# Third x bank, scores one step later, and the exp of the decay sums taken in the prologue

## The chip, the cores and the metric

The kernel runs on all 8 cores of one Trainium2 chip (trn2). Each core computes 64 of the 512 tokens (2 sequences of 256) and needs the 192 tokens ahead of its own for the scan; cores exchange nothing. The metric is device time in microseconds, of the slowest core, median over runs.

## What is computed

A decoder layer on x (2 x 256 x 512, fp32) with post-layernorm, in three parts. The first is a Mamba2 block and takes most of the time:

```python
proj = hidden @ in_proj_w.T                       # 8192 gate, 8192 x, 2 x 1024 B and C, 128 dt
xBC  = silu(conv1d(xBC, taps=4) + conv_b)
cs   = cumsum(dt * A)                             # per head, 128 heads of 64 channels
scores = einsum(C, B) * exp(cs[l] - cs[s]) (l >= s)
Y    = scores @ (x * dt) + exp(cs[l]) * C @ state + x * D
yg   = Y * silu(gate); out = rmsnorm_by_group(yg) * norm_w @ out_proj_w.T
```

Then cross attention on a context of 512 rows, and a feed-forward part with 4-bit weights. Each part is added to x and layer-normalised.

## The kernel before

**Tiling.** The 8192 x channels are 64 tiles of 128 channels (two heads each). Four tiles are a quad (8 heads), eight tiles a group (one B/C group, one norm group). `prologue` projects B, C and dt and computes cs; `main` is a loop of software-pipelined steps p = 0 to 85, 64 with a projection and 22 to drain, written out on each engine in its own order; `at(p, lag, every)` says which tile, quad or group an operation of step p belongs to. After it come attention and feed-forward, which the change does not touch.

**One tile through the loop.** SP loads its weights (`w_main`, 512 KB, ring of 5). ACT rounds the x half to `w_hi` (`halve`, L1032), POOL makes `w_lo` (`low`, L1423). PE multiplies: `project_x` (L815), 12 matmuls, into one of two banks `x_bank`, and must find the taps of tile n-2 done. ACT applies the first conv tap (`first_tap`, L1037), DVE the other three (L118), one step later. ACT applies silu (`silu_x`, L1054). PE transposes the tile into one bank `bank_tr` (L847), DVE multiplies it by dt (`weigh`, L1170), PE multiplies it by the scores (`scan`, L862) into `bank_y`.

**Per quad.** SP loads `cs_rows` from DRAM, broadcast to all partitions (`load_decays`, L761), into `csb`, which is `m_off`. DVE subtracts (`exponents`, L1179), POOL masks (`hide_future`, L1429), ACT takes the exp of both `m_own` and `m_off` (`decays`, L1058 and L1060), DVE multiplies both by C B (`scores_off`, L1189, `scores_own`, L1184). After the scan DVE adds the skip (`add_skip`, L1196, into `y1`) and gates (`gate_y`, L1204); ACT squares. The gate projection of a quad uses one of two banks `g_bank` (L111, L840, L1065, L1070). exp and silu are in different tables of ACT, so the exps of two quads are taken next to each other once per group, between two table loads.

**Per group.** POOL sums squares, PE reduces (`sum_squares`), DVE `mean`, POOL `root`, DVE `diagonal` (L1216), PE `spread_rstd`, DVE `normalize` and `weigh_channels` (L1221, L1226). Output projections (L885) run 22 steps behind. From step 35 on DVE also does `zero_points` every fourth step, and from step 14 on a dequantisation of the down weights every eighth (L1249, L1256).

**What orders the work.** Engines take their instructions in program order; a semaphore wait holds all that stands behind it. `reach(eng, sem, value)` waits unless the value is zero or less. In DVE's loop (L1277 on) a step is: add_skip, weigh, tap 1, gate_y, tap 2, exponents or scores, normalize, diagonal, tap 3, weigh_channels, mean, the rest.

## Time and profile before

| | us |
|---|---|
| median of 3 runs | 414.85 (413.92 lowest, 1780.26 highest) |
| the profiled execution | 413.4 |
| its span, slowest core (4) | 411.6 |
| spans of all cores | 405.7 to 411.6 |

The profile is of one execution, and the slowest core is shown. Some 2 us of its time lie outside the span. Times below count from the span's start; an instruction's length includes what it is held while it already started. The loop runs from about 65 to 326 us.

### The profile page before, as it was taken

The page shows a single profiled execution, that of the slowest core. Times are in us where ns is not written, and L with a number is a line of the kernel's source. Part 1 is how long each engine was busy: PE and PEld are TensorE (multiplying, and loading weights), DVE is VectorE, ACT ScalarE, POOL GpSimd, SP SyncE. Part 2 cuts the span into 40 slices and gives each one's busy share as a digit, 9 for nine tenths or more (in the row PEclk, how much of TensorE's full clock was granted, in tenths as well). Part 3 has the DMA queues.
Part 4 walks back from the last instruction along what each step waited for, and adds up shares of the span by engine and source line. Part 5 has one row for each costly group of instructions (what it writes and reads, how often), then busy time and mean ns, then how long its engine had stood idle before and what let it go on. Part 6 is the DMA issues. An engine that isn't in the chain of part 4 may idle for free.

```text
span 411.6 us, 8323 instructions; the slowest of 8 cores (405.7 to 411.6 us)
## 1 busy us (share of the span) xinstructions
PE 356.0 (86%) x2849; PEld 262.6 (64%) x2849; DVE 317.9 (77%) x751; ACT 220.8 (54%) x491; POOL 133.1 (32%) x129
## 2 busy tenths in 40 slices
PE   8898887887997997996996987998789889999993
PEld 4795566776786675874774775666563435776760
DVE  2671788898997897989998898898897398585443
ACT  4861648759667567676657458348440056152110
POOL 0430365444563453453542454245211000100000
PEclk9989999899998998999997899799699899999997
DMA  7998938487499996698696489195139100000000
GB/s 207 318 294 227 256 76 292 168 257 228 122 274 294 264 268 255 158 322 233 166 281 231 125 264 300 36 290 191 53 108 312 42 2 1 2 0 2 1 0 13
DMA packets 26824, 71.30 MB, mean 173 GB/s; under 512 B 3888, under 2 KB 4020, under 8 KB 26140
## 3 DMA queue, kind: packets, MB, share of 16 engines
q1 hardware_dynamic: 26784, 70.79, 57.5%
q8 instruction: 23, 0.38, 0.4%
q14 instruction: 17, 0.14, 0.1%
HBM read 70.61 MB, written 0.16 MB: 172 GB/s over the span
## 4 chain that ended last, share of the span: by engine, by line
DVE 27%; issue 26%; PE 25%; ACT 5%; POOL 0%; DVEq 0%; POOLq 0%; ACTq 0%
DVE v L118 9%; PE bank L885 5%; DVE m_m_own L1184 4%; PE bank L102 4%; PE bank L104 3%; PE bank L103 3%; DVE m_nib_dn L1238 3%; ACT L1058 2%; PE bank L862 2%; DVE m_x_dt L1170 2%; PE bank L931 2%; DVE zs_gu L1241 2%; PE bank L957 1%; ACT csb L1060 1%; DVE raw_w L1327 1%
## 5 line engine op out<-in xcount | busy, mean ns | idle before, releaser
L1423 POOL TENSOR_TENSOR w_lo<-raw_w,w_hi 128x512 fp32r<-128x512 f32 x61 | 82.8, 1357 | 125.6 <-ACT w_hi L1032 125.6
L102 PE MATMUL bank<-x_hi,w_hi 128*128 128x260 f32 x256 | 81.6, 319 | 24.2 <-DVE v L118 22.4
L118 DVE SCALAR_TENSOR_TENSOR v<-bank,first,v 128x256 f32<-128x256 f32 x192 | 91.5, 477 | 2.8
L102 PEld LDWEIGHTS bank<-x_hi,w_hi 128*128 128x128 f32 x256 | 50.5, 197 | 41.4 <-issue 33.8
L104 PE MATMUL bank<-x_hi,w_lo 128*128 128x260 f32 x256 | 74.8, 292 | 0.0
L103 PE MATMUL bank<-x_lo,w_hi 128*128 128x260 f32 x256 | 74.6, 291 | 0.0
L1037 ACT ACTIVATE v<-bank,first 128x256 f32<-128x256 f32 x62 | 34.9, 562 | 48.7 <-PE bank L104 48.2
L103 PEld LDWEIGHTS bank<-x_lo,w_hi 128*128 128x128 f32 x256 | 50.8, 198 | 0.2
L104 PEld LDWEIGHTS bank<-x_hi,w_lo 128*128 128x128 f32 x256 | 50.6, 198 | 0.0
L1054 ACT ACTIVATE m_xs<-v 128x256 f32<-128x256 f32 x64 | 26.5, 414 | 33.9 <-DVE v L118 33.9
L1032 ACT ACTIVATE w_hi<-raw_w 128x512 fp32r<-128x512 f32 x61 | 37.6, 616 | 0.4 <-PEq L164 0.4
L111 PE MATMUL bank<-raw_w,late 128*64 128x128 f32 x512 | 33.8, 273 | 1.1 <-PEq L164 1.1
L1393 DVE SCALAR_TENSOR_TENSOR csb<-bank,late,csb 128x64 f32<-128x64 f32 (+1 forms) x88 | 19.6, 276 | 19.2 <-ACT csb L1148 19.1
L885 PE MATMUL bank<-m_raw_o,m_yw 128*64 128x512 f32 x108 | 33.2, 680 | 0.0
L1170 DVE TENSOR_TENSOR m_x_dt<-bank,w_tok 128x256 f32<-128x256 f32 x64 | 26.4, 412 | 7.0 <-PE bank L848 7.0
L111 PEld LDWEIGHTS bank<-raw_w,late 128*64 128x64 f32 x512 | 27.7, 137 | 1.6 <-issue 1.5
L1189 DVE TENSOR_TENSOR csb<-csb,cb 128x512 f32<-128x512 f32 x16 | 18.6, 1164 | 12.6 <-ACT csb L1060 12.6
L847 PE MATMUL bank<-first,m_xs 128*128 128x128 f32 x64 | 18.6, 290 | 10.8 <-DVE m_x_dt L1170 10.8
L1459 POOL TENSOR_TENSOR m_rln<-m_var,first 64x1 f32<-64x1 f32 x3 | 1.6, 542 | 71.1 <-DVE m_var L1317 71.1
L862 PE MATMUL bank<-m_m_own,m_x_dt 128*64 128x64 f32 x256 | 22.5, 253 | 0.0
L1148 ACT ACTIVATE csb<-bank 128x64 f32<-128x64 f32 (+1 forms) x22 | 4.9, 222 | 32.0 <-PE bank L1015 31.3
L1047 ACT ACTIVATE m_xd<-m_xs,late 128x64 f32<-128x64 f32 x64 | 21.4, 335 | 0.0
(232 smaller groups left out, 744.5 us busy)
## 6 DMA issues: line engine op xcount, KB each, us to landing
raw_w<-in_w_main SPq DMA_DIRECT2D x64, 512.0 KB, 6.4
m_raw_o<-in_w_out SPq DMA_DIRECT2D x54, 256.0 KB, 6.0
raw_w<-in_w_pair SPq DMA_DIRECT2D x8, 512.0 KB, 9.8
csb<-cs_rows SPq DMA_DIRECT2D x16, 256.0 KB, 6.5
m_w_dn<-in_q_dn SPq DMA_DIRECT2D x10, 256.0 KB, 6.1
raw_w<-in_w_out SPq DMA_DIRECT2D x5, 512.0 KB, 8.8
q_gu<-in_q_gu SPq DMA_DIRECT2D x4, 344.0 KB, 9.4
p_wk<-in_wk_t SPq DMA_DIRECT2D x1, 1024.0 KB, 15.3
```

Of the source, the lines that this page charges most:

```text
L102: nc.tensor.matmul(out, w_hi, x_hi, start=first, stop=False)
L103: nc.tensor.matmul(out, w_hi, x_lo, start=False, stop=False)
L104: return nc.tensor.matmul(out, w_lo, x_hi, start=False, stop=last)
L111: ins = nc.tensor.matmul(out[n * OWN:n * OWN + OWN, :], x_own[:, kt, :], w[:, kt * P:kt * P + P], start=(kt == 0), stop=(kt == KT - 1), sk ...
L118: return nc.vector.scalar_tensor_tensor(out=v[:, 0:n], in0=pre[:, PAD - lag:PAD - lag + n], scalar=conv_w[:, col, TAPS - 1 - lag:TAPS - la ...
L862: ins = nc.tensor.matmul(bank_y[hs, o:o + OWN], x_dt[:, n % 3, s, hs], m[:, q % CS_RING, 2 * t + u, :], start=(s == 0), stop=(s == 1), ski ...
L885: nc.tensor.matmul(bank_acc[half:half + OWN, :], yw[:, g % 2, t, :], raw_out(n), start=(n < 2), stop=(n >= TILES - 2), skip_group_check=Tr ...
L1032: nc.scalar.activation(w_hi[:, n % HALVES, :], raw_w[:, slot(n), HID:], ACT.Copy).then_inc(S["w_hi"], 1)
L1037: nc.scalar.activation(v[:, n % 3, :], x_bank[n % 2][:, PAD:COLS], ACT.Identity, bias=K["conv_b"][:, n:n + 1], scale=K["conv_w"][:, n, TAP ...
L1054: nc.scalar.activation(xs[:, n % 3, :], v[:, n % 3, :], ACT.Silu).then_inc(S["silu"], 1)
L1170: nc.vector.tensor_tensor(x_dt[:, n % 3].rearrange("p s (u c) -> p s u c", u=2), bank_tr[:, 0:2 * P].rearrange("p (s u c) -> p s u c", s=2 ...
L1423: nc.gpsimd.tensor_tensor(w_lo[:, n % HALVES, :], raw_w[:, slot(n), HID:], w_hi[:, n % HALVES, :].bitcast(F32), ALU.subtract).then_inc(S[" ...
```

## The change

1. `x_bank` has three banks (0, 1, 3), `project_x(n)` waits for the taps of tile n-3 instead of n-2. `xs` has four buffers instead of three.
2. The gate stages of all quads share bank 2; the copies of one quad wait for those of the one before. `bank_y` holds two quads in its halves, so the scan of a quad waits for the `add_skip` before the last. `add_skip` writes straight into `yg`, and `gate_y` works in place; `y1` is gone.
3. The prologue takes exp of cs once on ACT (128 x 64) and stores it as `ecs_rows`; SP waits for that between its loads. `load_decays` makes two broadcast loads, cs into `m_own` and exp(cs) into `m_off`. The exp of `m_off` in the loop (L1060) is gone.
4. Transposes, scan, scores, `weigh`, `add_skip`, squares and the norm chain of a group come one step later.
5. On DVE `weigh` stands behind tap 1, `gate_y` and `normalize` between tap 2 and tap 3, and `diagonal`, `weigh_channels`, `mean`, exponents and scores behind tap 3. On ACT, in the step of the second exp, the first tap stands ahead of the halve.

```diff
--- before.py
+++ after.py
-W_RING, O_RING, HALVES, CS_RING = 5, 6, 3, 4
+W_RING, O_RING, HALVES, CS_RING, X_BANKS, XS_RING = 5, 6, 3, 4, 3, 4
...
+    ecs = sb("ecs", [P, OWN])
...
+            sp.wait_ge(S["dt_a"], 4)
+            sp.dma_start(dram["ecs_rows"], ecs[:]).then_inc(S["rows_out"], 16)
...
-            sp.wait_ge(S["rows_out"], 16)
+            sp.wait_ge(S["rows_out"], 32)
             for q in range(2):
-                sp.dma_start(K["csb"][:, q, :, :].rearrange("p h t -> p (h t)"),
-                             dram["cs_rows"][QH * q:QH * q + QH].rearrange("h t -> (h t)").partition_broadcast(P))\
-                    .then_inc(K["ld_cs"][q], 16)
+                for to, src in ((K["m_own"], "cs_rows"), (K["m_off"], "ecs_rows")):
+                    sp.dma_start(to[:, q, :, :].rearrange("p h t -> p (h t)"),
+                                 dram[src][QH * q:QH * q + QH].rearrange("h t -> (h t)").partition_broadcast(P))\
+                        .then_inc(K["ld_cs"][q], 16)
...
+                    nc.scalar.activation(ecs[:], cs[:, COLS - OWN:], ACT.Exp)
...
-    xs = sb("xs", [P, 3, SEQ])
+    xs = sb("xs", [P, XS_RING, SEQ])
     x_dt = sb("x_dt", [P, 3, 2, P])
-    m_own, m_off = sb("m_own", [P, CS_RING, QH, OWN]), K["csb"]
+    m_own, m_off = K["m_own"], K["m_off"]
...
-    y1, yg = sb("y1", [P, QUAD, OWN]), sb("yg", [P, 2, PER_GROUP, OWN])
+    yg = sb("yg", [P, 2, PER_GROUP, OWN])
...
-    x_bank, g_bank, bank_tr, bank_y, bank_acc, bank_r = banks[0:2], banks[2:4], banks[4], banks[5], banks[6], banks[7]
+    x_bank, g_bank = (banks[0], banks[1], banks[3]), banks[2]
+    bank_tr, bank_y, bank_acc, bank_r = banks[4:8]
...
             def load_decays(q):
                 reach(sp, S["scan"], QUAD * (q - CS_RING + 1))
-                sp.dma_start(m_off[:, q % CS_RING, :, :].rearrange("p h t -> p (h t)"),
-                             dram["cs_rows"][QH * q:QH * q + QH].rearrange("h t -> (h t)").partition_broadcast(P))\
-                    .then_inc(ld_cs[q % CS_RING], 16)
+                for to, src in ((m_own, "cs_rows"), (m_off, "ecs_rows")):
+                    sp.dma_start(to[:, q % CS_RING, :, :].rearrange("p h t -> p (h t)"),
+                                 dram[src][QH * q:QH * q + QH].rearrange("h t -> (h t)").partition_broadcast(P))\
+                        .then_inc(ld_cs[q % CS_RING], 16)
...
-                reach(pe, S["tap"], 3 * (n - 1))
+                reach(pe, S["tap"], 3 * (n - X_BANKS + 1))
...
-                    reach(pe, S["gate"], q - 1)
-                gate_pair(nc, g_bank[q % 2][:, pair * P:pair * P + P], [raw_w[:, slot(m), 0:HID] for m in (n, n + 1)],
...
+                reach(pe, S["gate"], q)
...
-                    reach(pe, S["y1"], q)
-                o = t * OWN
+                    reach(pe, S["y1"], q - 1)
+                o = (q % 2 * QUAD + t) * OWN
...
-                if at(p, 3) is not None:
-                    transpose_x(p - 3)
-                if at(p, 5) is not None:
-                    scan(p - 5)
+                if at(p, 4) is not None:
+                    transpose_x(p - 4)
+                if at(p, 6) is not None:
+                    scan(p - 6)
...
-                if at(p, 16, PER_GROUP) is not None:
-                    sum_squares(at(p, 16, PER_GROUP))
-                if at(p, 18, PER_GROUP) is not None:
-                    spread_rstd(at(p, 18, PER_GROUP))
+                if at(p, 17, PER_GROUP) is not None:
+                    sum_squares(at(p, 17, PER_GROUP))
+                if at(p, 19, PER_GROUP) is not None:
+                    spread_rstd(at(p, 19, PER_GROUP))
...
             def silu_x(n):
                 act.wait_ge(S["tap"], 3 * n + 3)
-                reach(act, S["tr"], n - 2)
-                reach(act, S["xd"], n - 2)
-                nc.scalar.activation(xs[:, n % 3, :], v[:, n % 3, :], ACT.Silu).then_inc(S["silu"], 1)
+                reach(act, S["tr"], n - XS_RING + 1)
+                reach(act, S["xd"], n - XS_RING + 1)
+                nc.scalar.activation(xs[:, n % XS_RING, :], v[:, n % 3, :], ACT.Silu).then_inc(S["silu"], 1)
...
             def decays(q):
                 act.wait_ge(S["mask"], q + 1)
                 nc.scalar.activation(m_own[:, q % CS_RING], m_own[:, q % CS_RING], ACT.Exp).then_inc(S["e_own"], 1)
-                act.wait_ge(ld_cs[q % CS_RING], 16 * (q // CS_RING + 1))
-                nc.scalar.activation(m_off[:, q % CS_RING], m_off[:, q % CS_RING], ACT.Exp).then_inc(S["e_off"], 1)
...
+                if at(p, 3, PER_GROUP) is not None:
+                    first_tap(p)
...
-                if at(p, 10, QUAD) is not None:
-                    square(at(p, 10, QUAD))
-                if at(p, 0) is not None and p >= AHEAD:
+                if at(p, 11, QUAD) is not None:
+                    square(at(p, 11, QUAD))
+                if at(p, 0) is not None and p >= AHEAD and p % PER_GROUP != 3:
                     first_tap(p)
...
             def exponents(q):
-                dve.wait_ge(ld_cs[q % CS_RING], 16 * (q // CS_RING + 1))
-                reach(dve, S["scan"], QUAD * (q - CS_RING + 1))
-                nc.vector.tensor_tensor(m_own[:, q % CS_RING], m_off[:, q % CS_RING],
+                dve.wait_ge(ld_cs[q % CS_RING], 32 * (q // CS_RING + 1))
+                nc.vector.tensor_tensor(m_own[:, q % CS_RING], m_own[:, q % CS_RING],
...
-                dve.wait_ge(S["e_off"], q + 1)
+                dve.wait_ge(ld_cs[q % CS_RING], 32 * (q // CS_RING + 1))
...
-                reach(dve, S["yg"], q)
-                nc.vector.tensor_tensor(y1[:], bank_y[:, 0:QUAD * OWN].rearrange("p (a t) -> p a t", a=QUAD),
+                reach(dve, S["yr"], q // 2 - 1)
+                nc.vector.tensor_tensor(yg[:, q // 2 % 2, (q % 2) * QUAD:(q % 2) * QUAD + QUAD, :],
+                                        bank_y[:, q % 2 * QUAD * OWN:(q % 2 + 1) * QUAD * OWN].rearrange("p (a t) -> p a t", a=QUAD),
                                         xd[:, q % 2], ALU.add).then_inc(S["y1"], 1)
...
             def gate_y(q):
                 dve.wait_ge(S["y1"], q + 1)
                 dve.wait_ge(S["gate"], q + 1)
-                reach(dve, S["yr"], q // 2 - 1)
-                half = slice((q % 2) * QUAD, (q % 2) * QUAD + QUAD)
-                nc.vector.tensor_tensor(yg[:, q // 2 % 2, half, :], y1[:], gate[:, q % 2], ALU.mult).then_inc(S["yg"], 1)
+                y = yg[:, q // 2 % 2, (q % 2) * QUAD:(q % 2) * QUAD + QUAD, :]
+                nc.vector.tensor_tensor(y, y, gate[:, q % 2], ALU.mult).then_inc(S["yg"], 1)
 
...
-                if at(p, 9, QUAD) is not None:
-                    add_skip(at(p, 9, QUAD))
-                if at(p, 4) is not None:
-                    weigh(p - 4)
+                if at(p, 10, QUAD) is not None:
+                    add_skip(at(p, 10, QUAD))
                 if at(p, 1) is not None and p - 1 >= TAPPED:
                     tap(p - 1, 1)
-                if at(p, 9, QUAD) is not None:
-                    gate_y(at(p, 9, QUAD))
+                if at(p, 5) is not None:
+                    weigh(p - 5)
                 if at(p, 1) is not None and p - 1 >= TAPPED:
                     tap(p - 1, 2)
+                if at(p, 10, QUAD) is not None:
+                    gate_y(at(p, 10, QUAD))
+                if at(p, 20, PER_GROUP) is not None:
+                    normalize(at(p, 20, PER_GROUP))
+                if at(p, 1) is not None and p - 1 >= TAPPED:
+                    tap(p - 1, 3)
+                if at(p, 19, PER_GROUP) is not None:
+                    diagonal(at(p, 19, PER_GROUP))
+                if at(p, 20, PER_GROUP) is not None:
+                    weigh_channels(at(p, 20, PER_GROUP))
+                if at(p, 18, PER_GROUP) is not None:
+                    mean(at(p, 18, PER_GROUP))
                 for n in range(2):
                     if at(p, n, PER_GROUP) is not None:
                         exponents(2 * at(p, n, PER_GROUP) + n)
-                    if at(p, 3 + 3 * n, PER_GROUP) is not None:
-                        scores_off(2 * at(p, 3 + 3 * n, PER_GROUP) + n)
-                        scores_own(2 * at(p, 3 + 3 * n, PER_GROUP) + n)
-                if at(p, 19, PER_GROUP) is not None:
-                    normalize(at(p, 19, PER_GROUP))
-                if at(p, 18, PER_GROUP) is not None:
-                    diagonal(at(p, 18, PER_GROUP))
-                if at(p, 1) is not None and p - 1 >= TAPPED:
-                    tap(p - 1, 3)
-                if at(p, 19, PER_GROUP) is not None:
-                    weigh_channels(at(p, 19, PER_GROUP))
-                if at(p, 17, PER_GROUP) is not None:
-                    mean(at(p, 17, PER_GROUP))
+                    if at(p, 4 + 3 * n, PER_GROUP) is not None:
+                        scores_off(2 * at(p, 4 + 3 * n, PER_GROUP) + n)
+                        scores_own(2 * at(p, 4 + 3 * n, PER_GROUP) + n)
...
-                if at(p, 15, PER_GROUP) is not None:
-                    add_squares(at(p, 15, PER_GROUP))
-                if at(p, 17, PER_GROUP) is not None:
-                    root(at(p, 17, PER_GROUP))
+                if at(p, 16, PER_GROUP) is not None:
+                    add_squares(at(p, 16, PER_GROUP))
+                if at(p, 18, PER_GROUP) is not None:
+                    root(at(p, 18, PER_GROUP))
```

DVE, a step of the loop with scores and normalisation (step 27 before, 28 after); L118 is a conv tap, L1170 (L1178 after) `weigh`, L1189 and L1184 (L1196 and L1191) the scores, L1221 and L1226 (L1228 and L1233) the normalisation. Before:

```order
L1170 TENSOR_TENSOR m_x_dt<-bank,w_tok 128x256
L118 SCALAR_TENSOR_TENSOR v<-bank,first,v 128x256 x2
L1189 TENSOR_TENSOR csb<-csb,cb 128x512
L1184 TENSOR_TENSOR m_m_own<-m_m_own,cb 128x512
L1221 TENSOR_TENSOR m_yw<-m_yg,bank 128x512
L118 SCALAR_TENSOR_TENSOR v<-bank,first,v 128x256
L1226 TENSOR_TENSOR m_yw<-m_yw,late 128x512
L1170 TENSOR_TENSOR m_x_dt<-bank,w_tok 128x256
L118 SCALAR_TENSOR_TENSOR v<-bank,first,v 128x256 x3
```

After:

```order
L118 SCALAR_TENSOR_TENSOR v<-bank,first,v 128x256
L1178 TENSOR_TENSOR m_x_dt<-bank,w_tok 128x256
L118 SCALAR_TENSOR_TENSOR v<-bank,first,v 128x256
L1228 TENSOR_TENSOR m_yw<-m_yg,bank 128x512
L118 SCALAR_TENSOR_TENSOR v<-bank,first,v 128x256
L1233 TENSOR_TENSOR m_yw<-m_yw,late 128x512
L1196 TENSOR_TENSOR m_off<-m_off,cb 128x512
L1191 TENSOR_TENSOR m_own<-m_own,cb 128x512
L118 SCALAR_TENSOR_TENSOR v<-bank,first,v 128x256
L1178 TENSOR_TENSOR m_x_dt<-bank,w_tok 128x256
L118 SCALAR_TENSOR_TENSOR v<-bank,first,v 128x256 x2
```

The scores moved from between the second and the third tap to behind the third, with only `weigh_channels` ahead of them, and `weigh` from ahead of the first tap to behind it.

ACT, the steps with the exps; L1037 (L1045) is the first tap, L1054 (L1062) silu, L1032 (L1040) halve, L1047 (L1055) the skip product, L1077 (L1083) the square. Before:

```order
L1054 ACTIVATE m_xs<-v 128x256
L1058 ACT_TABLE_LOAD
L1058 ACTIVATE m_m_own<-m_m_own 128x512
L1060 ACTIVATE csb<-csb 128x512
L1032 ACTIVATE w_hi<-raw_w 128x512
L1047 ACTIVATE m_xd<-m_xs,late 128x64
L1037 ACTIVATE v<-bank,first 128x256
L1058 ACTIVATE m_m_own<-m_m_own 128x512
L1060 ACTIVATE csb<-csb 128x512
L1054 ACT_TABLE_LOAD
L1054 ACTIVATE m_xs<-v 128x256
L1032 ACTIVATE w_hi<-raw_w 128x512
```

After:

```order
L1062 ACTIVATE m_xs<-v 128x256
L1066 ACT_TABLE_LOAD
L1066 ACTIVATE m_own<-m_own 128x512
L1045 ACTIVATE v<-bank,first 128x256
L1040 ACTIVATE w_hi<-raw_w 128x512
L1055 ACTIVATE m_xd<-m_xs,late 128x64
L1083 ACTIVATE m_sq<-m_yg 128x256
L1066 ACTIVATE m_own<-m_own 128x512
L1062 ACT_TABLE_LOAD
L1062 ACTIVATE m_xs<-v 128x256
L1040 ACTIVATE w_hi<-raw_w 128x512
```

The two exps of `csb` are gone, a first tap stands directly behind the first exp, and the square of a quad now falls into the stretch between the exps.

## Rows read from the trace of the kernel before

**Rows 1.** The page, busy time by engine, and PE's granted clock in 40 slices
```profile
PE 356.0 (86%) x2849; PEld 262.6 (64%) x2849; DVE 317.9 (77%) x751; ACT 220.8 (54%) x491; POOL 133.1 (32%) x129
...
PEclk9989999899998998999997899799699899999997
```

**Rows 2.** Loop stretches: length; PE, PEld, DVE, ACT, POOL busy; clock; DMA share; GB/s
```profile
68.59:95.37 26.78, 22.36 (x226) 19.84 (x225) 23.65 (x43) 19.85 (x43) 13.75 (x12) 0.94 0.67 214
95.37:122.35 26.98, 22.95 (x254) 20.16 (x253) 24.92 (x49) 20.06 (x45) 14.93 (x14) 1.00 0.72 206
122.35:153.16 30.81, 28.01 (x263) 21.64 (x261) 26.38 (x49) 20.03 (x45) 13.37 (x13) 0.94 0.97 272
153.16:182.80 29.64, 27.57 (x269) 21.41 (x267) 25.96 (x49) 20.25 (x44) 13.81 (x13) 0.94 0.76 240
182.80:214.67 31.87, 26.81 (x270) 20.85 (x268) 29.60 (x57) 20.37 (x45) 14.56 (x13) 1.00 0.83 236
214.67:248.57 33.90, 28.98 (x270) 22.14 (x268) 30.77 (x57) 20.36 (x45) 14.34 (x13) 0.90 0.67 209
248.57:282.58 34.01, 28.87 (x270) 22.02 (x268) 30.79 (x57) 20.37 (x45) 14.35 (x13) 0.90 0.68 215
282.58:304.00 21.42, 17.51 (x149) 13.34 (x147) 18.27 (x34) 12.06 (x26) 5.70 (x5) 0.84 0.19 59
```

**Rows 3.** Waits of PE and DVE, loop (66 to 305 us): total, times, longest
```profile
PE bank L102 <- DVE v L118: 22.4, 17, 3.1
PE bank L847 <- DVE m_x_dt L1170: 9.6, 7, 1.8
...
DVE csb L1189 <- ACT csb L1060: 12.6, 8, 1.7
```

**Rows 4.** DVE by line in the loop: busy us, mean ns, idle before
```profile
L1184 DVE TENSOR_TENSOR m_m_own<-m_m_own,cb 128x512 f32<-128x512 f32 x16 | 19.7, 1229 | 0.0
L1179 DVE TENSOR_TENSOR m_m_own<-csb,k_tok 128x512 f32<-128x512 f32 x15 | 18.7, 1246 | 0.0
L1189 DVE TENSOR_TENSOR csb<-csb,cb 128x512 f32<-128x512 f32 x16 | 18.6, 1164 | 12.6 <-ACT csb L1060 12.6
L1204 DVE TENSOR_TENSOR m_yg<-m_y,m_gate 128x256 f32<-128x256 f32 x14 | 10.8, 770 | 0.0
...
L1216 DVE TENSOR_SCALAR m_diag<-first,m_rstd 64x64 f32<-64x64 f32 x6 | 7.0, 1160 | 0.0
```

**Rows 5.** Timeline of one exp episode: start, length, engine, line, [idle before]
```profile
182.80 1.28 ACT L1058 ACT_TABLE_LOAD   x1
...
185.28 0.69 DVE L1189 TENSOR_TENSOR csb<-csb,cb 128x512 f32<-128x512 f32 x1 [1.70 <-ACT csb L1060]
185.85 1.27 POOL L1423 TENSOR_TENSOR w_lo<-raw_w,w_hi 128x512 fp32r<-128x512 f32 x1 [3.34 <-ACT w_hi L1032]
185.89 1.78 DVE L1184 TENSOR_TENSOR m_m_own<-m_m_own,cb 128x512 f32<-128x512 f32 x1
...
188.81 0.36 PE L102 MATMUL bank<-x_hi,w_hi 128*128 128x260 f32 x1 [1.92 <-DVE v L118]
```

**Rows 6.** Timeline of two steps without a gap on PE
```profile
197.07 0.47 PE L102 MATMUL bank<-x_hi,w_hi 128*128 128x260 f32 x1
...
201.40 1.52 DVE L118 SCALAR_TENSOR_TENSOR v<-bank,first,v 128x256 f32<-128x256 f32 x3
...
203.59 0.37 PE L102 MATMUL bank<-x_hi,w_hi 128*128 128x260 f32 x1
...
203.96 1.42 POOL L1423 TENSOR_TENSOR w_lo<-raw_w,w_hi 128x512 fp32r<-128x512 f32 x1 [0.45 <-ACT w_hi L1032]
```

**Rows 7.** Ten microseconds of the loop with the DMA engines full (columns as Rows 2)
```profile
180.00:190.00 10.00, 8.08 (x78) 6.48 (x79) 8.19 (x14) 9.49 (x20) 3.60 (x5) 1.00 1.01 235
```

**Rows 8.** Timeline of the prologue: the store of cs and the decay exp
```profile
18.02 0.33 SPq L186 DMA_DIRECT2D cs_rows<-p_cs  x1
...
18.08 0.46 ACT L410 ACTIVATE p_decay<-p_cs 128x192 f32<-128x192 f32 x1
```

25 lines of the change are left out of this document (14 added, 11 removed).

## The prediction

> **What bounds the kernel now.** I read the page's engine shares first, then the main loop in stretches of eight steps, then the waits, then one timeline. The page shows two engines close together: PE 86% and DVE 77% of the span [rows 1]. The eight stretches [rows 2] start where ACT loads its exp table, once per eight steps (the last one is the rest of the loop); they sum to 235.4 us of 411.6, so the loop is where the change can act. There DVE is busy 210.4 us and PE 203.1 us. In the last three full stretches DVE is the fuller one (29.60 of 31.87, 30.77 of 33.90, 30.79 of 34.01), while PE has some 5 us idle in each. In the third and fourth PE is at 28.01 of 30.81 and 27.57 of 29.64 and DVE has air.
>
> The waits of the loop [rows 3] tell how the two hold each other up. PE waits 22.4 us for conv taps before an x projection (two banks, so projection n waits for tap 3 of tile n-2) and 9.6 us for `weigh` before a transpose. Together 32.0 us, which is nearly all of PE's idle time (235.4 less 203.1 is 32.3). DVE waits 12.6 us, in 8 pieces, for the exp of `csb`.
>
> The timeline of one exp episode [rows 5] shows the knot: table load at 182.80 (1.28 us), exps, DVE idle 1.70 us until `scores_off` can start at 185.28, and tap 3, which stands behind the scores on DVE, comes late; PE idles 1.92 us before its projection at 188.81.
>
> The same rows show a second cost. `scores_own` starts at 185.89 and takes 1.78 us; the multiply of the same size at 185.28 takes 0.69. POOL's `low` ran from 185.85 for 1.27 us, so to 187.12, and 187.12 plus about 0.6 is where the DVE instruction ends. So a DVE instruction that reads two SBUF tensors and meets `low` waits for its end. Over the loop [rows 4] the 16 + 15 + 16 scores and exponents take 19.7 + 18.7 + 18.6 = 57.0 us; at 0.69 they would take 32.4. So 24.6 us, some 3.1 per stretch, are such waits. `diag` takes 1.16 us for 64x64 elements for the same reason.
>
> **The change part by part.**
>
> *Third x bank.* Projection n now waits for tap 3 of tile n-3. The 22.4 us of PE waits lose their cause. What is late next: PE's transposes still need `weigh` of the same step, now placed behind tap 1, so PE can't run more than about a step ahead of DVE. The gain is therefore not 22.4, but what the fuller engine of each stretch leaves.
>
> *exp of cs in the prologue.* ACT loses 16 exps, and DVE no longer waits for them: 12.6 us of DVE waits go. The 16 other exps and the table loads remain. They stand now as silu, table load, exp, first tap, halve, skip, square, exp, table load, silu: an estimate of 5.7 us between the two silus (two loads at 1.28 [rows 5], the other eight at 0.3 to 0.5 us each), where a step of the loop is some 3.3 us. The first tap behind this run is needed by DVE three steps after the first silu, so I cost the excess at nothing in the late stretches and at 1 us in the first two, whose steps are shorter; bounds 0 and 2.4 us per stretch.
>
> *Scores, exponents and diag behind tap 3, scores a step later.* POOL's `low` follows ACT's halve, which follows silu, which follows tap 3: it starts 1.04 us after tap 3 ends (three taps from 201.40 for 1.52 us, `low` at 203.96) and holds for 1.3 to 1.4 [rows 6]. Before, the scores stood between tap 2 and tap 3 of the next step, in that stretch of time. Now they start at tap 3's end. A pair takes 0.6 + 0.6: the second starts at 0.6, before `low`, and goes free. Where `weigh_channels` stands ahead of them (one step in eight) the second one starts at 1.2 and meets `low`: about 1.1 us back. `diag` goes free (0.9 per stretch back). The zero-point instructions still meet `low`. `gate_y`, now behind tap 2, can meet it more often: mean 770 ns now [rows 4], free about 420, bounds 0 to 1.3 us for each of two per stretch; I take 0.7 per stretch in all. Net: 3.1 + 0.9 - 1.1 - 0.7 = 2.2 us of DVE time per stretch; bounds 0 and 4.
>
> *scan and add_skip share bank_y by halves; both gate stages share one bank.* PE now may write a bank while DVE (`add_skip`) or ACT (`silu_gate`) reads its other half. No row of before shows that. Bounds: nothing, and, if PE stood still for each read, 32 reads of about 0.4 us, 13 us. I take nothing: ACT and DVE use different banks at full speed next to PE in every row, and most reads won't coincide. The Trainium skill (PSUM — Partial Sum Buffer, section on bank collisions) says that the hardware neither arbitrates nor stalls there, but raises an error; by it the price is zero.
>
> *Second broadcast load per quad.* 14 more loads of 256 KB in the loop (3.7 MB), issued by SP beside the old ones, and 2 more in the prologue, which land in a gap before the loop. The seven full stretches moved 48.7 MB (rates by lengths, rows 2); they'd move 52.4. The third stretch has the DMA engines at 0.97 already, so I give it no gain at all. At the length forecast below the need is 52.4 MB / 196 us = 267 GB/s, while rows with the engines full show 272 (the third stretch) and 235 GB/s [rows 7]. So this is near a bound, and the reason for the first rival below. The Trainium skill (DMA: Bandwidth & Descriptors, Specifications) gives some 358 GB/s of HBM per core; by that there would be ample room and the third stretch too would shorten by some 2 us. The rows at a full share are lower, and I go by them.
>
> *Prologue.* SP must wait for the decay exp before the second small store: `cs_rows` went out at 18.02, the exp that it waits for ends at 18.54 [rows 8]; with the new 128x64 exp ahead of it, SP is held some 0.9 us, and the weight loads behind it are issued that much later. They took 10 to 15 us to land, a full queue; I cost it at nothing, 0.9 us if not.
>
> *Drain.* Everything behind the scan is one step later: the last sum of squares, its mean, root, diag and spread stand behind one more pair of out projections. I take +1 us, bounds 0 and 2.
>
> **The sum**, stretch by stretch: the fuller of PE's busy time and DVE's less 2.2 us, plus 1 us of waits that remain because steps are uneven (2 in the first two, for ACT) [rows 2].
> First: PE 22.36 + 2 = 24.4 (was 26.8). Second: 22.95 + 2 = 25.0 (27.0). Third: kept at 30.8 by DMA. Fourth: PE 27.57 + 1 = 28.6 (29.6). Fifth: DVE 27.4 + 1 = 28.4 (31.9). Sixth: 28.6, but PE 28.98 is fuller at the clock it had, so near 29.6 with 0.6 to spare (33.9). Seventh: 29.6 (34.0). Rest: 19.8 (21.4). Sum 216.2, that is 19.2 less. PE's own pace allows it: two steps from 197.07 to 203.59 without a gap are 3.26 us each [rows 6], 26.1 for eight.
> No gain from the clock is in this. PE's granted clock is 0.90 in the sixth and seventh stretch and 0.84 in the last, which is 20% of the sixth at 1.2 instead of 2.4 GHz, and there it fell after PE's idle time in the exp episode. If it stays up, up to some 5 us more.
> The profiled execution took 413.4 us: 413.4 - 19.2 + 1 = 395.2. The median shown is 414.85 (the lowest 413.92), 0.3% above it, so I say 396.
>
> **The rivals.**
> *DMA becomes the bound (slower).* The place is the wait of `halve` for its weight tile; an idle PE then also loses clock. It speaks for this that the third stretch is at 0.97 and one row has 235 GB/s at a full share; against, that no engine waited for a DMA in the loop, even in that stretch. At 235 GB/s the 52.4 MB take 223 us against 214 now: 413.4 + 9 = 422 us. It decides below 245 GB/s (214 us); for slower by 2% the rate must be under 236.
> *Collisions with `low` only change place.* If POOL meets `gate_y`, the zero points and the second score as often as it met the old order, DVE keeps its 29.60, 30.77 and 30.79: stretches of 30.6, 31.8, 31.8, and 0.3 and 0.9 more in the first two. Gain 11.4, less 1: 403 us. For it: `low` runs once per step wherever the rest stands, a third of the time.
> *No change.* The waits on taps turn into waits on `weigh` of the same length, because the bank of transposes stays single and `weigh` stands 0.4 us later. For it: DVE is the fuller engine late in the loop. Against: DVE's own 12.6 us of waits go in any case. 408 to 414, say 411 us.
>
> **How the numbers follow.** Forecast 0.64 (388 to 402), collisions move 0.17, no change 0.13, DMA 0.06. A measurement of this kernel tells about 2% from no change, 8.3 us. The forecast and most of the second (0.13) are faster by more: 0.77. Within 2%: 0.04 + 0.13 + 0.01 = 0.18. Slower: 0.05. The range: upward to 411, which takes in the second rival and part of the third; downward PE's 32 us of idle time all gone and a few more from the clock would be 380; I go to 385.
>
> **What would show it.** Right: no wait of DVE for ACT before `scores_off`; PE's waits on `v` gone and those on `m_x_dt` above 9.6 but under 20 us; scores and exponents near 0.7 to 0.9 us in the mean instead of 1.2; the third stretch the least changed; the first and fifth to seventh shorter by 2 to 5 us. Wrong: ACT or PE waiting for `raw_w` loads (then DMA), or DVE's busy time in the loop still near 210 us (then collisions), or PE's waits on `weigh` near 30 us.

## The result, and the profile after

| | median us | runs | ratio to before, 95% interval |
|---|---|---|---|
| before | 415.26 | 413.92 to 415.67 | |
| changed | 419.36 | 418.98 to 426.85 | 1.0107 (1.008 to 1.0135) |

(One run of 1780.26 us of the kernel before is left out of its range; the median of the four counts it.) The ratio leaves out the slow run of 426.85 us, in which cores 4 to 7 were granted a clock of 0.89 to 0.91, against 0.94 to 0.96 in the others. The change cost 1.1%: clear of the noise, as the interval lies above 1, but less than 2%. I had said 396 us, and 419 lies outside the range. The profiled execution took 418.98 us, the span of its slowest core (5) 417.2. The spans of the cores now go from 391.2 (core 0) to 417.2; before they went from 405.7 to 411.6.

The page of the changed kernel, core 5, the same two lines as [rows 1] and the line on DMA (busy tenths of the DMA engines in 40 slices):

```profile
PE 362.6 (87%) x2849; PEld 266.8 (64%) x2849; DVE 286.9 (69%) x751; ACT 209.4 (50%) x476; POOL 132.5 (32%) x129
...
PEclk9998999698998996989989988998989699999998
DMA  8999987658889999999888889799467000000000
```

DVE went down by 31 us and ACT by 11, as meant. PE has hardly become fuller (87% instead of 86%). The eight stretches, columns as [rows 2]:

```profile
68.26:97.43 29.17, 22.30 (x198) 19.44 (x198) 20.34 (x43) 17.85 (x41) 11.12 (x9) 0.88 0.67 207
97.43:125.75 28.32, 23.95 (x244) 20.73 (x243) 19.84 (x46) 18.63 (x42) 13.86 (x13) 0.92 0.83 213
125.75:161.73 35.98, 29.30 (x264) 21.95 (x262) 23.19 (x49) 18.74 (x42) 14.05 (x14) 0.93 0.95 241
161.73:194.23 32.50, 30.41 (x274) 24.13 (x273) 21.90 (x49) 18.52 (x42) 14.42 (x14) 0.89 0.98 260
194.23:225.98 31.75, 27.25 (x264) 21.46 (x263) 26.84 (x57) 18.89 (x42) 15.46 (x16) 0.95 0.91 247
225.98:258.19 32.21, 29.08 (x269) 22.56 (x267) 26.38 (x57) 18.65 (x42) 14.44 (x14) 0.89 0.84 236
258.19:289.87 31.68, 28.11 (x271) 21.57 (x267) 25.61 (x57) 18.85 (x42) 13.72 (x12) 0.95 0.92 232
289.87:311.00 21.13, 18.95 (x175) 13.67 (x171) 18.38 (x44) 13.59 (x31) 6.31 (x7) 0.94 0.53 168
```

Read the last two columns: the DMA engines are at 0.83 to 0.98 from the second to the seventh stretch and move 213 to 260 GB/s. Before, only the third (0.97, 272 GB/s) and the fifth (0.83, 236 GB/s) were at 0.83 or more. DVE is at 26 of 32 us where it was at 30 of 34. Before, `halve` waited for no weight load in the loop on any of the eight cores. Now the waits of the loop (60 to 310 us) name the new bound:

```profile
ACT w_hi L1040 <- DMA raw_w<-in_w_main: 56.4, 23, 5.9
DVE v L118 <- ACT v L1045: 34.7, 24, 4.6
PE bank L855 <- DVE m_x_dt L1178: 30.3, 17, 3.2
...
DVE m_own L1186 <- DMA m_off<-ecs_rows: 18.5, 8, 4.5
```

`halve` waits 56.4 us for weights (22.7 on core 0, the least of the eight), and the first taps and `weigh` are late behind it. Two old waits are gone: DVE's 12.6 us for the exp, and PE's 22.4 for taps. What is left in front of a projection is one wait of 2.7 us for POOL's `low`. DVE by line in the loop, beside [rows 4]:

```profile
L1191 DVE TENSOR_TENSOR m_own<-m_own,cb 128x512 f32<-128x512 f32 x16 | 14.2, 884 | 0.0
L1196 DVE TENSOR_TENSOR m_off<-m_off,cb 128x512 f32<-128x512 f32 x16 | 13.3, 834 | 0.0
L1186 DVE TENSOR_TENSOR m_own<-m_own,k_tok 128x512 f32<-128x512 f32 x16 | 12.3, 767 | 18.9 <-DMA m_off<-ecs_rows 18.5 <-PEq L165 0.4
```

The two scores and the exponents took 57.0 us before and take 39.8 now (14.2 + 13.3 + 12.3). And the loads from 60 to 310 us, with the median time from issue to landing in the last column, before:

```profile
raw_w<-in_w_main SPq DMA_DIRECT2D x58, 512.0 KB, 6.1
...
csb<-cs_rows SPq DMA_DIRECT2D x14, 256.0 KB, 6.3
```

and in the changed kernel:

```profile
raw_w<-in_w_main SPq DMA_DIRECT2D x57, 512.0 KB, 13.2
...
m_own<-cs_rows SPq DMA_DIRECT2D x14, 256.0 KB, 9.6
m_off<-ecs_rows SPq DMA_DIRECT2D x14, 256.0 KB, 14.5
```

An x weight tile takes twice as long to land. So the time went to the loads. The experiments ask why (the whole program loads 4 MB more, on 71), and what the other parts of the change are worth once the loads are out of the way.

### The profile page after: what moved, and what is told of

It is laid out like the page before. It is cut to its first block, busy times and chain, and to the rows that moved or that the text cites. A ratio compares the mean times of both kernels' runs of the same rounds, so it can differ in the third digit from the quotient of the medians.

```text
span 417.2 us, 8326 instructions; the slowest of 8 cores (391.2 to 417.2 us)
## 1 busy us (share of the span) xinstructions
PE 362.6 (87%) x2849; PEld 266.8 (64%) x2849; DVE 286.9 (69%) x751; ACT 209.4 (50%) x476; POOL 132.5 (32%) x129
## 3 DMA queue, kind: packets, MB, share of 16 engines
q1 hardware_dynamic: 29232, 75.02, 66.4%
## 4 chain that ended last, share of the span: by engine, by line
PE 33%; DMA 27%; issue 17%; DVE 12%; ACT 6%; SPq 3%; POOL 0%; POOLq 0%; ACTq 0%; DVEq 0%
DMA raw_w<-in_w_main 14%; DMA m_off<-ecs_rows 12%; PE bank L893 5%; PE bank L102 4%; PE bank L111 3%; PE bank L103 3%; PE bank L104 3%; PE bank L870 3%; PE bank L292 2%; DVE v L118 2%; PE bank L939 2%; PE bank L235 2%; DVE m_nib_dn L1245 2%; PE bank L855 2%; DMA raw_w<-in_w_pair 1%
## 5 line engine op out<-in xcount | busy, mean ns | idle before, releaser
L118 DVE SCALAR_TENSOR_TENSOR v<-bank,first,v 128x256 f32<-128x256 f32 x192 | 91.5, 477 | 36.8 <-ACT v L1045 34.7
L102 PE MATMUL bank<-x_hi,w_hi 128*128 128x260 f32 x256 | 83.8, 327 | 3.4 <-POOL w_lo L1430 2.7
L103 PE MATMUL bank<-x_lo,w_hi 128*128 128x260 f32 x256 | 76.2, 298 | 0.0
L102 PEld LDWEIGHTS bank<-x_hi,w_hi 128*128 128x128 f32 x256 | 52.0, 203 | 24.9 <-issue 14.9
L1040 ACT ACTIVATE w_hi<-raw_w 128x512 fp32r<-128x512 f32 x61 | 38.0, 624 | 57.0 <-DMA raw_w<-in_w_main 56.4
L103 PEld LDWEIGHTS bank<-x_lo,w_hi 128*128 128x128 f32 x256 | 52.3, 204 | 0.2
L104 PEld LDWEIGHTS bank<-x_hi,w_lo 128*128 128x128 f32 x256 | 52.3, 204 | 0.0
L1045 ACT ACTIVATE v<-bank,first 128x256 f32<-128x256 f32 x62 | 34.5, 557 | 28.9 <-PE bank L104 28.8
L855 PE MATMUL bank<-first,m_xs 128*128 128x128 f32 x64 | 19.2, 300 | 30.4 <-DVE m_x_dt L1178 30.3
L111 PE MATMUL bank<-raw_w,late 128*64 128x128 f32 x512 | 35.5, 282 | 2.2 <-PEq L165 1.3
L1062 ACT ACTIVATE m_xs<-v 128x256 f32<-128x256 f32 x64 | 26.3, 411 | 14.3 <-DVE v L118 14.1
L855 PEld LDWEIGHTS bank<-first,m_xs 128*128 128x128 f32 x64 | 9.3, 145 | 37.4 <-issue 24.0
L1400 DVE SCALAR_TENSOR_TENSOR m_off<-bank,late,m_off 128x64 f32<-128x64 f32 (+1 forms) x88 | 19.6, 276 | 19.0 <-ACT m_off L1156 18.9
L1178 DVE TENSOR_TENSOR m_x_dt<-bank,w_tok 128x256 f32<-128x256 f32 x64 | 26.3, 411 | 1.3 <-PE bank L856 1.3
L1186 DVE TENSOR_TENSOR m_own<-m_own,k_tok 128x512 f32<-128x512 f32 x16 | 12.3, 767 | 18.9 <-DMA m_off<-ecs_rows 18.5
L870 PE MATMUL bank<-m_own,m_x_dt 128*64 128x64 f32 x256 | 22.6, 253 | 0.0
L1055 ACT ACTIVATE m_xd<-m_xs,late 128x64 f32<-128x64 f32 x64 | 21.4, 336 | 0.0
## 6 DMA issues: line engine op xcount, KB each, us to landing
raw_w<-in_w_main SPq DMA_DIRECT2D x64, 512.0 KB, 12.6
m_off<-ecs_rows SPq DMA_DIRECT2D x16, 256.0 KB, 14.5
```

The lines of the kernel that those rows point to most:

```text
L102: nc.tensor.matmul(out, w_hi, x_hi, start=first, stop=False)
L103: nc.tensor.matmul(out, w_hi, x_lo, start=False, stop=False)
L104: return nc.tensor.matmul(out, w_lo, x_hi, start=False, stop=last)
L111: ins = nc.tensor.matmul(out[n * OWN:n * OWN + OWN, :], x_own[:, kt, :], w[:, kt * P:kt * P + P], start=(kt == 0), stop=(kt == KT - 1), sk ...
L118: return nc.vector.scalar_tensor_tensor(out=v[:, 0:n], in0=pre[:, PAD - lag:PAD - lag + n], scalar=conv_w[:, col, TAPS - 1 - lag:TAPS - la ...
L855: nc.tensor.transpose(bank_tr[:, 0:P], xs[:, n % XS_RING, P:], K["ident"][:])
```

## The experiments

Each kernel ran beside the kernel before on the same chip, 413.8 to 415.4 us; kernels are compared by their ratio to it.

### First four: is it the second load, and its bytes?

**e1_exp_back**: the changed kernel, with the exp of cs in the loop again.

```diff
-                for to, src in ((m_own, "cs_rows"), (m_off, "ecs_rows")):
+                for to, src in ((m_off, "cs_rows"),):
...
                 nc.scalar.activation(m_own[:, q % CS_RING], m_own[:, q % CS_RING], ACT.Exp).then_inc(S["e_own"], 1)
+                nc.scalar.activation(m_off[:, q % CS_RING], m_off[:, q % CS_RING], ACT.Exp).then_inc(S["e_off"], 1)
```

> The changed kernel with one part undone: the exp of cs is again done by ScalarE in the loop, in `decays`, and each quad has one broadcast load of 256 KB instead of two; the third x bank, the one-step lag and the new order stay. Theory (the second load per quad makes DMA the bound): most of the loss goes, the waits of `w_hi` for `raw_w` (56.4 us after) fall under 10 us, landing of the x weights goes from 12.6 us back towards 6 to 8 us, and the time is the forecast's less the gain of the exp: 396 to 402 us. Rival (something else of the change is slow, such as halves of a bank that are written and read at once, or the longer lag): it stays at 415 to 421 us.

Measured: 397.12 us, ratio 0.9545 (0.948 to 0.961). `halve` waited 4.2 us for weights instead of 56.4 (0 to 12 on the eight cores), and x weights landed in 8.6 us, a little above the 6 to 8 that I expected. The whole loss sits in part 3 of the change, and the rest is worth 4.5%.

**e2_no_second_load**: the load gone, the exp not put back.

```diff
-                for to, src in ((m_own, "cs_rows"), (m_off, "ecs_rows")):
+                for to, src in ((m_own, "cs_rows"), (m_off, "ecs_rows"))[0:2 if q < CS_RING else 1]:
```

> The changed kernel without 12 of the 14 loads of exp(cs) in the loop: from the fifth quad on, `m_off` is used as it stands, so the scores of the earlier window are left wrong; no instruction of an engine goes. Theory (bytes on the DMA queue): 394 to 399 us, which is the forecast with its own step on DMA repaired, since ScalarE's 16 exps are gone as well. Rival (the loss is in the order on the engines): 415 to 421 us.

Measured: 398.09 us, 0.9578 (0.9507 to 0.9649). So the 16 exps that e1 has and this kernel lacks cost nothing that can be told.

**e3_before_more_loads**: the kernel before with the second load.

```diff
-                sp.dma_start(m_off[:, q % CS_RING, :, :].rearrange("p h t -> p (h t)"),
...
+                for to in (m_own, m_off):
+                    sp.dma_start(to[:, q % CS_RING, :, :].rearrange("p h t -> p (h t)"),
```

> The kernel before with a second broadcast load of 256 KB for each of the 14 later quads, of `cs_rows` into `m_own`, which `exponents` then overwrites; nothing else changes. Theory (DMA near its bound): the loop of before is 8% longer than the forecast and so has some room; it gets slower by 3 to 10 us (418 to 425), and the x weights land in 8 us or more instead of 6.1. Rival (3.7 MB more cost nothing, the loss lies elsewhere): 414 to 416 us, landing unchanged.

Measured: 424.35 us, 1.0232 (1.016 to 1.0304). The x weights landed in 11.1 us. So the load by itself slows the kernel before as well, by 1.6 to 3.0%. Both loads of a quad read the same row of `cs_rows` here.

**e4_plain_load**: the same bytes, from different rows.

```diff
+                for to, src in ((m_own, dram["cs_rows"][QH * q:QH * q + QH].rearrange("h t -> (h t)").partition_broadcast(P)),
+                                (m_off, dram["w_out"][q])):
```

> The changed kernel with the second load of each later quad turned from a broadcast of one row of 2 KB to 128 partitions into a plain load of 128 different rows of 2 KB (out weights): same bytes into the same place, same queue, but `m_off` then holds weights, so the scores of the earlier window are left wrong. If the bytes written count: 415 to 421 us as after. If it is the broadcast (many reads of one address, on several cores): 396 to 402 us.

Measured: 396.27 us, 0.9559 (0.9486 to 0.9631). My theory of bytes fell here: 3.7 MB more through the same queue cost nothing that can be told from e2 (0.9578), which has the same work on the engines. Something about this load is slow, not its size.

### What is slow about it

**e5_one_weight_row** broadcasts a row of the weights.

```diff
+                                (m_off, dram["w_out"][q, 0])):
+                    sp.dma_start(to[:, q % CS_RING, :, :].rearrange("p h t -> p (h t)"), src.partition_broadcast(P))\
```

> The changed kernel with the second load of each later quad again a broadcast of one row of 2 KB to 128 partitions, but of a row of the out weights instead of `ecs_rows`; `m_off` then holds weights, so the scores of the earlier window are left wrong. Two theories are left after the plain load of the same bytes gave back the loss. If the repeated read of one row is what is slow: 415 to 423 us, as after. If it is something about the tensor `ecs_rows` (where it lies, that it was written shortly before): 394 to 400 us.

Measured: 402.6 us, 0.9706 (0.964 to 0.9771), in between and in neither range.

**e6_eight_copies** reads each of 8 copies for 16 partitions.

```diff
+                                 dram[src][:, QH * q:QH * q + QH].rearrange("r h t -> r (h t)").unsqueeze(1)
+                                 .broadcast_to([COPIES, P // COPIES, QH * OWN]))\
```

> The changed kernel with both tables stored in the prologue as 8 copies; a load reads each copy for 16 partitions, so that a row of 2 KB is read 16 times and not 128 times. Bytes loaded and everything on the engines stay. If reads of one address queue behind each other: the loss goes, 392 to 399 us, x weights land in 8 us or less, and `w_hi` waits for `raw_w` fall under 15 us. If a broadcast is slow for another reason, or the bytes are: 412 us or more. The stores of the prologue are 1,024 packets of 256 bytes each instead of 128, which may cost 1 to 3 us there.

Measured: 427.33 us, 1.0358 (1.0301 to 1.0414), slower than the change itself; x weights landed in 12.3 us, `halve` waited 49.8 us. Its loop starts later on most cores (the first exp table load of core 3 at 74.4 us, against 67.8 in the changed kernel; of core 0 at 66.8 against 67.1), so part of the 8 us more is the stores of the prologue. But the loop is not relieved at all. This speaks against queueing of many reads on one row, but does not settle it, as the edit changes more than the number of reads: the copies lie elsewhere, and each of these loads ended with 9 completion events in the trace instead of 16, which may mean that it ran on fewer of the 16 DMA engines. e19 below is the clearer test: there each row is still read 128 times.

**e10_plain_internal** reads different rows of an internal tensor.

```diff
+            sp.dma_start(dram["own_copy"], dram["w_out"][0]).then_inc(S["rows_out"], 16)
...
+                                (m_off, dram["own_copy"])):
```

> The changed kernel with the second load of each later quad turned into a plain load of 128 different rows of 2 KB from an internal DRAM tensor of 256 KB that the prologue fills with out weights; `m_off` then holds weights, so the scores of the earlier window are left wrong. So far: plain rows of the weight tensor 396.3 us, one broadcast row of it 402.6, one broadcast row of the internal `ecs_rows` 419.4, and 8 copies of it 427. If a read from an internal tensor is what is slow: 412 to 425 us. If only the broadcast is: 395 to 400 us. A value near 405 would say that both count.

Measured: 398.69 us, 0.9594 (0.9562 to 0.9626). An internal tensor is not slow as such.

**e16_spaced_rows** spreads the 16 rows of the table.

```diff
-    dram["ecs_rows"] = nc.dram_tensor("ecs_rows", (HEADS, OWN), F32, kind="Internal").ap()
+    dram["ecs_rows"] = nc.dram_tensor("ecs_rows", (QUADS, P, QH * OWN), F32, kind="Internal").ap()
...
+                                (m_off, dram["ecs_rows"][q, 0])):
```

> The changed kernel with `ecs_rows` laid out so that the row of 2 KB of each quad lies 256 KB from the next one (instead of 2 KB), as the rows of the out weights did in the run that took 402.6 us; values and loads stay, the tensor is internal still. A plain load from an internal tensor has cost no more than one from an input. If what made the broadcast of `ecs_rows` 17 us dearer than that of a weight row is where the rows lie (close to each other and to `cs_rows`, which is read at the same time): 399 to 405 us. If it is that the tensor is internal, or written in this launch: 415 to 422 us.

Measured: 402.79 us, 0.9677 (0.9622 to 0.9732). Where the rows lie in DRAM matters, for the same bytes in the same pattern.

**e19_far_rows** keeps the table in one piece and puts it 2 MB further.

```diff
-    dram["ecs_rows"] = nc.dram_tensor("ecs_rows", (HEADS, OWN), F32, kind="Internal").ap()
+    dram["ecs_rows"] = nc.dram_tensor("ecs_rows", (64, HEADS, OWN), F32, kind="Internal").ap()
...
+                for to, src in ((m_own, dram["cs_rows"]), (m_off, dram["ecs_rows"][63])):
```

> The changed kernel with the rows of `ecs_rows` 2 KB apart as they are, but the whole table 2 MB away from `cs_rows`. 402.8 us with the quads' rows 256 KB apart. If the slow reads come from the two tables lying side by side while a row of each is read at the same time: 399 to 405 us. If they come from the rows of one table lying close to each other, or from an unlucky place alone: 414 to 421 us.

Measured: 395.01 us, 0.9514 (0.9462 to 0.9565). This is the change, computing all that it computes, with one table at another address: 24 us less, and below both ranges that I had given. Its slowest core (2, span 394.5), columns as [rows 2], from the first exp table load to the eighth:

```profile
69.08:93.68 24.60, 21.97 (x216) 19.40 (x215) 21.21 (x42) 18.27 (x41) 13.97 (x12) 0.93 0.81 239
93.68:117.65 23.97, 22.07 (x243) 19.30 (x242) 20.77 (x47) 18.76 (x43) 12.96 (x12) 1.00 0.80 229
117.65:149.95 32.30, 28.30 (x269) 21.52 (x269) 23.41 (x49) 18.78 (x42) 13.80 (x13) 1.00 1.02 272
149.95:177.58 27.63, 26.30 (x267) 20.68 (x266) 22.24 (x49) 18.89 (x42) 13.85 (x14) 1.00 0.99 289
177.58:209.44 31.86, 27.66 (x269) 21.55 (x267) 26.31 (x57) 18.69 (x43) 16.40 (x16) 0.95 0.96 267
209.44:237.56 28.12, 26.35 (x271) 20.79 (x267) 25.97 (x57) 18.88 (x43) 14.93 (x13) 1.00 0.88 270
237.56:267.23 29.67, 27.91 (x271) 21.54 (x267) 25.93 (x57) 18.88 (x43) 14.90 (x13) 0.94 0.93 268
```

From the third stretch on the engines, at shares like those of the changed kernel, move 267 to 289 GB/s instead of 232 to 260. Its waits in the loop, and its landings from 60 to 310 us:

```profile
ACT w_hi L1040 <- DMA raw_w<-in_w_main: 20.5, 14, 3.8
...
PE bank L855 <- DVE m_x_dt L1178: 14.5, 10, 3.3
```

```profile
raw_w<-in_w_main SPq DMA_DIRECT2D x59, 512.0 KB, 9.7
...
m_own<-cs_rows SPq DMA_DIRECT2D x14, 256.0 KB, 7.6
m_off<-ecs_rows SPq DMA_DIRECT2D x14, 256.0 KB, 9.5
```

Not only the moved load lands sooner: x weights take 9.7 us instead of 13.2, `cs_rows` 7.6 instead of 9.6. (The five loads of `w_out` into `raw_w` are the exception, 10.0 instead of 7.7.) PE's granted clock is higher too, 1.00 in four of these seven stretches against 0.88 to 0.95 in those of the changed kernel, so part of the 24 us is clock.

### What the rest of the change is worth

The base is e1 (0.9545), with the old exp and one load per quad.

**e7_two_banks** is e1 without the third x bank.

```diff
-W_RING, O_RING, HALVES, CS_RING, X_BANKS, XS_RING = 5, 6, 3, 4, 3, 4
+W_RING, O_RING, HALVES, CS_RING, X_BANKS, XS_RING = 5, 6, 3, 4, 2, 4
```

> The kernel with the exp back on ScalarE and one broadcast load (397.1 us), with the third x bank undone too: projection n again waits for tap 3 of tile n-2. By the forecast the bank is what takes the 22.4 us of waits on taps away: 405 to 412 us, with 15 us or more of TensorE waits on taps back. Rival (the new order on VectorE had already taken these waits away, as tap 3 stands ahead of the scores): 396 to 400 us.

Measured: 396.33 us, 0.9591 (0.9546 to 0.9636). The bank is worth nothing here, and PE does not wait for taps in the loop of this kernel either.

**e8_scores_before_tap3** is e1 with exponents, scores and `diag` in front of tap 3.

```diff
+                for n in range(2):
+                    if at(p, n, PER_GROUP) is not None:
+                        exponents(2 * at(p, n, PER_GROUP) + n)
...
                 if at(p, 1) is not None and p - 1 >= TAPPED:
                     tap(p - 1, 3)
```

> The same kernel (exp back, three banks), with exponents, scores and `diag` put back between tap 2 and tap 3 of their step; the lag of one step more stays. By the forecast's step on collisions they then meet POOL's `low` again: their mean goes from some 0.75 us back to 1.2, VectorE's busy time in the loop up by 15 to 20 us, the time to 403 to 409 us. Rival (with a third bank and air on VectorE the collisions cost nothing on the path): 396 to 400 us.

Measured: 397.8 us, 0.9615 (0.9573 to 0.9657). The pages of e1 and of e8, busy time by engine:

```profile
PE 357.5 (90%) x2849; PEld 263.2 (66%) x2849; DVE 284.5 (72%) x751; ACT 217.7 (55%) x491; POOL 133.3 (34%) x129
```

```profile
PE 352.7 (89%) x2849; PEld 259.8 (66%) x2849; DVE 302.3 (76%) x751; ACT 217.5 (55%) x491; POOL 132.2 (33%) x129
```

The collisions with `low` are back, 17.8 us of DVE's time (exponents and scores take 51.6 us, in e1 36.7), and the kernel is not slower by anything that can be told from e1 or e7: they fall into time in which nothing waits for DVE.

**e11_banks_and_scores** undoes both.

```diff
-W_RING, O_RING, HALVES, CS_RING, X_BANKS, XS_RING = 5, 6, 3, 4, 3, 4
+W_RING, O_RING, HALVES, CS_RING, X_BANKS, XS_RING = 5, 6, 3, 4, 2, 4
```

(with the order of e8)

> The kernel with the exp back (397.1 us), with the third x bank undone (396.3 alone) and the scores back between tap 2 and tap 3 (397.8 alone) both at once. If the two are two ways to the same gain, each enough by itself, undoing both brings the waits on taps back: 405 to 414 us. If neither has a part in it and the lag of one more step is what pays: 396 to 400 us.

Measured: 397.09 us, 0.9543 (0.9503 to 0.9584). PE waits 8.8 us for taps again, of the 22.4 before, and it costs nothing: neither has a part in the gain.

**e12_only_lag** undoes the order of DVE and ACT and the banks as well; the lag stays, with the fourth `xs` buffer, the halves of `bank_y` and `add_skip` straight into `yg`.

```diff
-    x_bank, g_bank = (banks[0], banks[1], banks[3]), banks[2]
+    x_bank, g_bank = banks[0:2], banks[2:4]
...
+                if at(p, 5) is not None:
+                    weigh(p - 5)
                 if at(p, 1) is not None and p - 1 >= TAPPED:
                     tap(p - 1, 1)
```

> The same with all of the order of VectorE and ScalarE as before (`weigh` ahead of tap 1, `first_tap` in its old place) and the old banks of x and gate: of the change only the lag of one more step for transposes, scans and scores stays, with the fourth buffer of `xs` and the scan's bank in halves. If the lag is what pays: 396 to 401 us. If the order of VectorE is: 408 to 415 us.

Measured: 391.69 us, 0.9422 (0.9365 to 0.9479). The lag alone beats both kernels by more than I expected, and is faster than e1 and e19, which have the rest of the change on top. Its page, busy time by engine:

```profile
PE 350.2 (90%) x2849; PEld 258.1 (66%) x2849; DVE 296.9 (76%) x751; ACT 218.6 (56%) x491; POOL 134.2 (34%) x129
```

Its waits in the loop, beside 22.4, 9.6 and 12.6 in [rows 3] (the last has no row here, it is gone):

```profile
PE bank L102 <- DVE v L118: 9.0, 9, 2.6
...
PE bank L850 <- DVE m_x_dt L1172: 6.4, 4, 1.9
```

**e15_lag_undone** is e12 with every lag one less again.

```diff
-                if at(p, 4) is not None:
-                    transpose_x(p - 4)
+                if at(p, 3) is not None:
+                    transpose_x(p - 3)
...
-                    if at(p, 4 + 3 * n, PER_GROUP) is not None:
+                    if at(p, 3 + 3 * n, PER_GROUP) is not None:
```

> The kernel with the lag alone (391.7 us), with the lag undone and the fourth buffer of `xs` and the halves of the scan's bank kept: it should be the kernel before in all that counts. If the lag itself pays: 411 to 417 us. If the buffers pay: 390 to 396 us.

Measured: 414.94 us, 0.9991 (0.9963 to 1.0019). The waits of the kernel before are back:

```profile
PE bank L102 <- DVE v L118: 23.4, 18, 3.0
DVE m_off L1190 <- ACT m_off L1062: 12.6, 8, 1.7
```

The buffers and the bank in halves by themselves give and cost nothing; the gain comes with the lag. Whether the lag needs them was not tried.

**e17_scores_not_lagged** is e12 with the scores alone a step sooner.

```diff
-                    if at(p, 4 + 3 * n, PER_GROUP) is not None:
-                        scores_off(2 * at(p, 4 + 3 * n, PER_GROUP) + n)
+                    if at(p, 3 + 3 * n, PER_GROUP) is not None:
+                        scores_off(2 * at(p, 3 + 3 * n, PER_GROUP) + n)
```

> The kernel with the lag alone (391.7 us), with the scores put back to the step in which they stood before, in which they wait for the exp of ScalarE; transposes, `weigh`, scan and all behind it stay a step later. If what pays in the lag is that VectorE no longer waits 12.6 us for the exp: 402 to 412 us, and that wait is back. If what pays is the looser exchange of `weigh` and transposes between TensorE and VectorE: 391 to 396 us.

Measured: 403.38 us, 0.9738 (0.9699 to 0.9778), in its loop the old wait:

```profile
DVE m_off L1190 <- ACT m_off L1062: 12.3, 8, 1.8
```

So of the lag's 5.8%, 3.2 points are the scores' and 2.6 those of transposes, `weigh`, scan and all behind it.

**e13_weigh_behind_tap** and **e14_first_tap_early** put one part each of the new order onto e12: `weigh` behind tap 1 and `gate_y` behind tap 2, and the early first tap.

```diff
                 if at(p, 1) is not None and p - 1 >= TAPPED:
                     tap(p - 1, 1)
+                if at(p, 5) is not None:
+                    weigh(p - 5)
```

> The kernel with the lag alone (391.7 us), with one part of the new order on VectorE: `weigh` behind tap 1 and `gate_y` behind tap 2, as in the changed kernel. The lag with the scores in their old place, but with this order, the early first tap and one gate bank took 397.1 us. If the order of `weigh` is what costs these 5.4 us (TensorE waits for `weigh` before a transpose): 395 to 399 us, and the waits of TensorE on `m_x_dt` up by 8 us. If not: 390 to 393 us.

Measured: 396.01 us, 0.9524 (0.9486 to 0.9561), PE's wait for `weigh` 8.6 us and for taps 12.9, DVE's for the first tap 20.4 (12.6 in e12).

```diff
+                if at(p, 3, PER_GROUP) is not None:
+                    first_tap(p)
                 if at(p, -AHEAD) is not None and p > 0:
                     halve(p + AHEAD)
```

> The kernel with the lag alone (391.7 us), with one part of the new order on ScalarE: once in eight steps the first tap stands ahead of `halve` and not behind it. It makes `halve`, and with it POOL's `low` and the x projection of two steps later, late by one activation of some 0.5 us: 391 to 393 us, no more than 1.5 us up. If it is the cause of the 5.4 us that the rest of the order costs: 395 to 399 us.

Measured: 391.68 us, 0.9417 (0.9373 to 0.946). The order of `weigh` and `gate_y` costs about 1%, nearly all that the new order costs; the waits rose in three places, not by the 8 us in one that I expected.

**e18_lag_spaced** is e12 with the rows of its one table spread.

```diff
-    dram["cs_rows"] = nc.dram_tensor("cs_rows", (HEADS, OWN), F32, kind="Internal").ap()
+    dram["cs_rows"] = nc.dram_tensor("cs_rows", (QUADS, P, QH * OWN), F32, kind="Internal").ap()
```

> The kernel with the lag alone (391.7 us), with the rows of `cs_rows` 256 KB apart instead of 2 KB. Rows close together made a second broadcast load 17 us dearer in the changed kernel, where DMA was the bound. Theory: here DMA has some room, so of the 14 loads that are left the same cause costs little: 389 to 392 us. If each load costs alike whatever the room: 380 to 386 us. It should beat both kernels either way.

Measured: 392.02 us, 0.9471 (0.9429 to 0.9514). No gain: with one table the spacing of its rows makes no difference. Moving that table as a whole was not tried.

## Why the prediction was wrong

**The step that failed is "Second broadcast load per quad".** I costed it at nothing (in the third stretch I gave no gain, in the others no price), by comparing a need of 267 GB/s with rates of 272 and 235 GB/s. It cost 24 us (419.4 against 395.0 with only the table moved). The rival "DMA becomes the bound", with 422 us and 6%, is what happened, in the place it named: `halve` waits for its weight tile. Its 223 us at 235 GB/s are near what the seven stretches show, 221.6 us with 52.0 MB, also 235 GB/s. I had given it little because no engine waited for a DMA in the third stretch. But the error was not in the bytes, neither in my sum nor in the rival's: e4 moved the same bytes in 396.3 us, and e19 carried 267 to 289 GB/s in its filled stretches. That the rival's rate fits is therefore luck: the row that it took had another mix of loads. The rates in the rows of before were rates of that mix of loads; the new load changed the mix, and nothing there bounded it. The Trainium skill (DMA: Bandwidth & Descriptors, Specifications) gives some 358 GB/s of HBM per core. The highest of the stretches shown here has 289.

**With one table moved, the total comes near the forecast, in part by luck.** Seven stretches, in us:

| | 1 | 2 | 3 | 4 | 5 | 6 | 7 | sum |
|---|---|---|---|---|---|---|---|---|
| forecast | 24.4 | 25.0 | 30.8 | 28.6 | 28.4 | 29.6 | 29.6 | 196.4 |
| changed | 29.2 | 28.3 | 36.0 | 32.5 | 31.8 | 32.2 | 31.7 | 221.6 |
| e19, table moved | 24.6 | 24.0 | 32.3 | 27.6 | 31.9 | 28.1 | 29.7 | 198.2 |

The parts differ more than the total: the fifth stretch, forecast 3.5 us shorter, did not move. And in e19 PE is busy 180.6 us in these stretches, where it was 185.6, since its clock stayed higher; the forecast counted no gain from the clock. My 19.8 us for the rest of the loop do not follow from my own rule either, which gives 18.5 (17.51 + 1); and DVE's busy time before adds up to 210.3 us, not 210.4.

**Several of its reasons fell, and the total hid that.** The sum took the fuller engine of each stretch plus a little; how the waits go, it left open, and I filled that in wrongly.

- *Third x bank.* PE's waits for taps went, as said. The bank isn't why: e7 has two banks, no such waits and the same time. With the lag and none of the rest 9.0 of the 22.4 us are left (e12), and without the lag all are back, 23.4 (e15).
- *exp of cs in the prologue.* The 12.6 us went. They go without it (e1, e12), since the scores stand a step later; e17 brings them back. With the table moved it is worth 0.9514 against 0.9545, within the intervals. So it gave nothing that can be measured. One thing goes with it: `halve` waits for weights 17 to 24 us on the eight cores of e19 and 12 to 24 in e2, but 0 to 12 in e1. That ScalarE, rid of the exps, waits for weights instead is argued, not shown: e1 also loads 1.1 MB less than e2, and 4.2 MB less than e19.
- *Collisions.* DVE's time fell by what I said and more: 57.0 to 39.8 us on three lines, 210.3 to 182.5 in all stretches, 27.9 against my 17.6. On the path it is worth nothing (e8), so the premise of the sum, that DVE's fullness sets the late stretches, did not hold: the e12 kernel has 296.9 us of DVE and is faster than e1 with 284.5.
- *Halves of a bank.* Nothing for `bank_y`, as I took it (e15). But the case that I priced did not arise: in the changed kernel none of the 48 reads of `bank_y` by `add_skip` on cores 0, 2 and 5 overlaps a matmul of the scan, and none of the 32 reads by `silu_gate` on cores 0 and 5 a matmul of the gate. What a write and a read of one bank at the same time would do, no run here shows. The shared gate bank was not tried by itself.
- *The new order.* I gave `weigh` behind tap 1 no price of its own; it costs, with `gate_y`, about 1% (e13).
- *The lag* was in my sum only as +1 us of drain. It is the whole gain, 5.8% with its buffers. From the last exp table load shown in the loop to the end it took 129.0 us before (411.6 less 282.58) and 127.3 after (417.2 less 289.87), so the drain shows no loss.
- *Prologue.* The first stretch starts at 68.26, before at 68.59, but that core of before is the latest of the eight: the medians are 68.0 and 65.4 us. Kernels without the second store lie at 66.8 (e12) and 67.4 (e1, e15), kernels with it at 66.4 (e16) to 68.9 (e19), so no price shows above the differences from run to run.
- *PE's wait for `weigh`* was to be 9.6 to 20 us: 30.3 in the changed kernel (28.1 in the window of [rows 3]), behind late weights, and 14.5 in e19. The near 30 us were one of my signs of being wrong, and waits for `raw_w` another; the third stretch, which was to change least, grew most, from 30.8 to 36.0 us.
- *Rivals.* "Collisions only change place" and "No change" are out: collisions went, and without the slow loads the time is 5% less.

**What stays open.** Why the place of a table costs so much. Shown is that two tables of 32 KB, declared one after the other and read by broadcast loads issued back to back, slow the loads; that the second table, put at the far end of a tensor of 2 MB, no longer does; that rows 256 KB apart remove two thirds; and that spreading the rows of a single table gains nothing (e18). Two loads of one row issued back to back (e3) cost 2.3%. These distances are those of the program: no run shows at which addresses the tensors lay. Nor is it shown whether the two tables must lie near each other, or whether the first place of `ecs_rows` is slow by itself: e19 changes both, and moving `cs_rows` instead was not tried. That the two streams meet in the same part of the DRAM fits, but no run shows DRAM's inside. e5's 402.6 us, with a weight row in another tensor, and e16's 402.8 have one thing in common, rows 256 KB apart; whether that spacing has a price of its own was not tried beside a second table. Nor is shown why the cores differ. It is not one core: core 0 was hardly touched in the profiled execution (391.2 us), and in two other executions core 2 was the shortest (398.1 and 395.0) and core 0 took 417.6 and 409.6.

## What to carry to other kernels

Before a step is priced by the resource that it fills, ask what lies idle because of order: moving the consumers one step later, with no operation saved, gave 5.8%, and on top of it a third bank, an exp moved ahead and a new order gave nothing that can be measured. Price a new load by its own kind, not by the average rate of the loads that are there; small DRAM tables that are re-read by broadcast deserve one run with their address moved. And when parts come together, test them one by one: with the table moved the total came within 1 us of the forecast, while three of its reasons did not hold.

## What the hardware showed that I had not expected

- The same program with one 32 KB table put 2 MB further on in a larger DRAM tensor takes 395.0 us instead of 419.4. With 75.0 MB on the queue in both, the packets kept the 16 DMA engines busy for 66.8% of 394.5 us (263.5) and 66.4% of 417.2 us (277.0).
- The slow loads spread the cores: the spans of one execution differ by 20 to 26 us in three of the changed kernel (391.2 to 417.2 in the profiled one), and by 6 to 12 with the table moved (385.9 to 394.5).
- A plain load of 256 KB from an internal tensor and one from an input cost the same to within 0.4% (0.9594 and 0.9559).
